# Per-head values and local blending in place of combined value-output weights, in a windowed attention stack on 8 cores

## The edit

Values are now projected for each head by two 512-column products (`value`), copied out by ScalarE (`vcopy`), and a DMA makes a copy moved by one window of 32 partitions (`shift`). `blend` multiplies the values of one head and window with the transposed probabilities, in 128 small products for a full tile, and `out` has 8 products with the output weights. `mix`, `xturn`, `vo`, `vocopy`, `move` and all `fill`, `pad` and `prime` steps are gone. A half of the probabilities is transposed by one instruction. The roots are taken by ScalarE (Sqrt) and a reciprocal and three small VectorE steps behind it. All step lists have a new order.

```diff
 TENSOR_STEPS = [
-    ("pad", 1, 3), ("vo", 2, 2), ("pad", 2, 3), ("prime", 1, 0), ("xturn", 0, 2), ("hid", 0, 3), ("sums", 0, 1),
-    ("pad", 2, 3), ("pad", 1, 3), ("fill", 1, 1), ("nturn", 0, 1), ("pad", 3, 3), ("pad", 1, 3), ("vo", 3, 2),
-    ("down", 0, 3), ("pad", 3, 3), ("pad", 1, 3), ("fill", 3, 0), ("fill", 1, 1), ("project", 0, 0), ("vo", 0, 1),
-    ("mix", 0, 2), ("mix", 2, 2), ("nback", 0, 1), ("mix", 1, 2), ("mix", 3, 2), ("spread", 0, 1), ("pad", 2, 3),
-    ("project", 1, 0), ("score", 0, 1), ("out", 0, 2), ("project", 2, 0), ("mean", 0, 2),
-    ("pad", 1, 3), ("vo", 1, 1), ("var", 0, 2), ("fill", 1, 2), ("project", 3, 0), ("rows", 0, 2),
+    ("score", 0, 2), ("hid", 0, 3), ("value", 1, 1), ("down", 0, 3), ("sums", 0, 1), ("value", 0, 1),
+    ("nturn", 0, 1), ("project", 3, 0), ("blend", 0, 2), ("project", 0, 0), ("nback", 0, 1), ("out", 0, 2),
+    ("spread", 0, 1), ("mean", 0, 2), ("project", 1, 0), ("var", 0, 2), ("project", 2, 0), ("rows", 0, 2),
 ]
 VECTOR_STEPS = [
-    ("flip", 1, 3), ("new", 0, 4), ("split", 0, 2), ("split", 1, 2), ("split", 2, 2), ("split", 3, 2), ("sine", 0, 1),
-    ("keyed", 0, 2), ("cosine", 0, 1), ("sine", 1, 1), ("cosine", 1, 1), ("max", 0, 2), ("lower", 0, 2),
-    ("max", 1, 2), ("lower", 1, 2), ("psum", 0, 2), ("x1", 0, 3), ("inverse", 0, 2), ("sine", 2, 1), ("cosine", 2, 1),
-    ("veps", 0, 3), ("psum", 1, 2), ("gain", 0, 3), ("inverse", 1, 2), ("sine", 3, 1), ("cosine", 3, 1),
-    ("flip", 0, 2), ("gated", 0, 3), ("floor", 0, 1), ("gated", 1, 3), ("gated", 2, 3),
+    ("flip", 0, 2), ("floor", 0, 1), ("recip", 0, 1), ("newton", 0, 1), ("newton", 1, 1), ("newton", 2, 1),
+    ("cosine", 3, 0), ("split", 0, 1), ("split", 1, 1), ("split", 2, 1), ("split", 3, 1), ("sine", 3, 0),
+    ("sine", 0, 0), ("x1", 0, 2), ("cosine", 0, 0), ("keyed", 0, 1), ("veps", 0, 2), ("cosine", 1, 0),
+    ("sine", 1, 0), ("gain", 0, 2), ("sine", 2, 0), ("max", 1, 1), ("lower", 1, 1), ("max", 0, 1), ("lower", 0, 1),
+    ("gated", 0, 2), ("gated", 2, 2), ("gated", 1, 2), ("cosine", 2, 0), ("psum", 1, 1), ("inverse", 1, 1),
+    ("psum", 0, 1), ("inverse", 0, 1), ("new", 0, 2), ("flip", 1, 1),
 ]
 SCALAR_STEPS = [
-    ("zcopy", 2, 2), ("nrows", 0, 1), ("zcopy", 1, 2), ("square", 0, 0), ("zcopy", 3, 2), ("exp", 0, 1),
-    ("square", 1, 0), ("center", 0, 2), ("xsq", 0, 2), ("vocopy", 1, 1), ("exp", 1, 1), ("square", 2, 0),
-    ("bias", 0, 2), ("xcopy", 0, 1), ("square", 3, 0), ("vocopy", 2, 1), ("gelu", 0, 2), ("nevac", 0, 0),
-    ("gelu", 2, 2), ("gelu", 1, 2), ("move", 0, 1), ("move", 1, 1), ("vocopy", 3, 1), ("vocopy", 0, 0),
-    ("zcopy", 0, 1),
+    ("vcopy", 0, 1), ("zcopy", 0, 2), ("nrows", 0, 1), ("square", 3, 0), ("center", 0, 2), ("xsq", 0, 2),
+    ("square", 0, 0), ("square", 1, 0), ("bias", 0, 2), ("gelu", 0, 2), ("gelu", 2, 2), ("gelu", 1, 2),
+    ("exp", 1, 1), ("square", 2, 0), ("exp", 0, 1), ("vcopy", 1, 0), ("nevac", 0, 0), ("nroot", 0, 0),
 ]
 GPSIMD_STEPS = [
-    ("nroot", 1, 1), ("add", 3, 1), ("scale", 0, 1), ("scale", 1, 1), ("pnorm", 0, 1), ("power", 0, 2), ("add", 1, 0),
-    ("pnorm", 1, 1), ("add", 0, 0), ("add", 2, 0), ("nroot", 0, 0),
+    ("add", 1, 1), ("add", 2, 1), ("add", 0, 0), ("power", 0, 2), ("scale", 1, 1), ("scale", 0, 1), ("pnorm", 1, 1),
+    ("pnorm", 0, 1), ("add", 3, 0),
 ]
 SYNC_STEPS = [
-    ("swap", 2, 5), ("swap", 3, 5), ("swap", 0, 4), ("swap", 1, 4),
+    ("swap", 3, 1), ("swap", 2, 1), ("swap", 1, 1), ("swap", 0, 0), ("shift", 0, 1),
 ]
...
-    return [(kind, n, u) for kind, n, u in steps_of if kind not in ("mix", "zcopy") or WIN * n >= first_query(u)]
+    return steps_of
...
-            def load_vo(layer):
-                sync.dma_start(w_vt_sb[:, :, :], w_vt[layer].rearrange("(c p) d -> p c d", p=P)).then_inc(vo_in, 16)
-                sync.dma_start(w_o_sb[:, :, :], w_o[layer].rearrange("(c p) d -> p c d", p=P)).then_inc(vo_in, 16)
+            def load_v(layer):
+                sync.dma_start(w_v_sb[:, layer % 2, :], w_v[layer]).then_inc(v_in, 16)
+
+            def load_o(layer):
+                sync.dma_start(w_o_sb[:, layer % 2, :, :], w_o[layer].rearrange("(c p) d -> p c d", p=P)).then_inc(o_in, 16)
...
+                elif kind == "shift":
+
+                    sp.wait_ge(val_copied.sem, val_copied.all(u, range(2)))
+                    sp.wait_ge(blended.sem, blended.at(u - 2))
+                    sync.dma_start(val_late[WIN:, u % 2, :], val[0:P - WIN, u % 2, :]).then_inc(val_moved, 16)
+                    if tile:
+                        sp.wait_ge(val_copied.sem, val_copied.all(u - 1, range(2)))
+                        sync.dma_start(val_late[0:WIN, u % 2, :], val[P - WIN:, (u - 1) % 2, :]).then_inc(val_moved, 16)
 
...
-                elif kind == "nroot":
-
-                    pool.wait_ge(n_floored.sem, n_floored.at(u))
-                    if n == 0:
-                        pool.wait_ge(n_split.sem, n_split.at(u - 2, SPLIT - 1))
-                    heads = slice(HEADS * n, HEADS * (n + 1))
-                    nc.gpsimd.tensor_tensor(rnorm[:, u % 2, heads], n_x[:, u % 2, heads], minus_half[:, :], ALU.pow).then_inc(n_rooted.sem, 1)
...
+                elif kind == "vcopy":
+
+
+                    act.wait_ge(blended.sem, blended.at(u - 2))
+                    act.wait_ge(val_moved, moved_by(u - 1))
+                    act.wait_ge(valued.sem, valued.at(u, n))
+                    made = ps_r[use_of("r", ("value", n, u))[0] % 2]
+                    nc.scalar.activation(val[:, u % 2, 512 * n:512 * (n + 1)], made, ACT.Copy).then_inc(val_copied.sem, 1)
...
+                elif kind == "nroot":
+
+                    act.wait_ge(n_inverse.sem, n_inverse.at(u - 1))
+                    act.wait_ge(n_floored.sem, n_floored.at(u))
+                    nc.scalar.activation(n_root[:, :], n_x[:, u % 2, :], ACT.Sqrt, scale=ROOT_SCALE ** 2).then_inc(n_rooted.sem, 1)
...
-                elif kind == "move":
-
-                    act.wait_ge(flipped.sem, flipped.at(u, n))
-                    heads = slice(PAIRS * WIN * n, PAIRS * WIN * (n + 1))
-                    for w in range(4):
-                        to = w ^ 1
-                        ins = nc.scalar.activation(pt[WIN * to:WIN * (to + 1), w % 2, heads], pt_away[WIN * w:WIN * (w + 1), heads], ACT.Copy)
-                    ins.then_inc(moved.sem, 1)
                 elif kind == "zcopy":
                     act.wait_ge(attended.sem, attended.at(u - 2))
-                    act.wait_ge(mixed.sem, mixed.at(u, n))
-                    nc.scalar.activation(z[:, u % 2, :, WIN * n:WIN * (n + 1)], ps_z[n // 2].rearrange("p (h n) -> p h n", n=WIN), ACT.Copy).then_inc(z_copied.sem, 1)
-                elif kind == "vocopy" and tile == TT - 1 and layer + 1 < DEPTH:
-
-                    act.wait_ge(attended.sem, attended.at(u - TT))
-                    copy_vo(layer + 1, n, ps_n)
+                    act.wait_ge(blended.sem, blended.at(u))
+                    nc.scalar.activation(z[:, u % 2, :, lo:].rearrange("p c (w n) -> p w c n", n=WIN),
+                                         ps_blend[:, lo // WIN:, :].rearrange("p w (c n) -> p w c n", n=WIN), ACT.Copy).then_inc(z_copied.sem, 1)
                 elif kind == "center":
...
+                elif kind == "recip":
+                    dve.wait_ge(n_rooted.sem, n_rooted.at(u))
+                    dve.wait_ge(n_refined.sem, n_refined.at(u - 1, 2))
+                    nc.vector.reciprocal(n_inv[:, :], n_root[:, :]).then_inc(n_inverse.sem, 1)
+                elif kind == "newton":
+
+                    dve.wait_ge(n_inverse.sem, n_inverse.at(u))
+                    if n == 0:
+                        dve.wait_ge(n_refined.sem, n_refined.at(u - 1, 2))
+                        nc.vector.tensor_tensor(n_sq[:, :], n_inv[:, :], n_inv[:, :], ALU.mult).then_inc(n_refined.sem, 1)
+                    elif n == 1:
+                        dve.wait_ge(n_refined.sem, n_refined.at(u, 0))
+                        nc.vector.scalar_tensor_tensor(out=n_sq[:, :], in0=n_sq[:, :], scalar=-0.5 * ROOT_SCALE ** 3, in1=n_x[:, u % 2, :],
+                                                       op0=ALU.mult, op1=ALU.mult).then_inc(n_refined.sem, 1)
+                    else:
+                        dve.wait_ge(n_refined.sem, n_refined.at(u, 1))
+                        dve.wait_ge(n_split.sem, n_split.at(u - 2, SPLIT - 1))
+                        dve.wait_ge(scaled.sem, scaled.all(u - 2, range(2)))
+                        nc.vector.scalar_tensor_tensor(out=rnorm[:, u % 2, :], in0=n_sq[:, :], scalar=1.5 * ROOT_SCALE, in1=n_inv[:, :],
+                                                       op0=ALU.add, op1=ALU.mult).then_inc(n_refined.sem, 1)
                 elif kind == "split":
 
...
-                    dve.wait_ge(mixed.sem, mixed.at(u - 1, 3))
+                    dve.wait_ge(blended.sem, blended.at(u - 2))
                     dve.wait_ge(p_normed.sem, p_normed.at(u, n))
```

(153 more changed lines are left out.)

41 lines of the change are left out of this document (11 added, 30 removed).

## The program it belongs to

```python
DIM, DEPTH, HEADS, DIM_HEAD, WINDOW = 128, 6, 16, 64, 32
def attn_layer(x, Wqkv, qs, ksc, Wo):
    q, k, v = jnp.split(x @ Wqkv, 3, -1)       # 16 heads of 64 each
    q, k = l2norm(q) * qs, l2norm(k) * ksc     # then rotary position
    ...
    out = local_attention(q, k, v)             # a window of 32 queries sees its own and the previous 32 keys
    return out @ Wo
def ffn_layer(x, g, bln, W1, b1, W2, b2):
    xn = (x - mu) / jnp.sqrt(var + 1e-05) * g + bln
    a, gate = jnp.split(xn @ W1 + b1, 2, -1)
    return a * gelu(gate) @ W2 + b2
for i in range(DEPTH):
    x = attn_layer(shift_tokens(x), ...) + x
    x = ffn_layer(shift_tokens(x), ...) + x
```

## Where the time went without the edit

| engine | busy us | share of span | instructions |
|---|---|---|---|
| TensorE products (PE) | 461.2 | 83% | 5798 |
| TensorE weight loads (PEld) | 366.5 | 66% | 5799 |
| VectorE (DVE) | 344.7 | 62% | 812 |
| ScalarE (ACT) | 287.0 | 52% | 609 |
| GpSimd (POOL) | 295.5 | 53% | 261 |

### Profiler output for the unedited kernel

The page is one execution under the profiler, slowest core; times in us unless marked ns, Lnnn a source line. Parts: engine busy times, 40 slices in busy tenths (PEclk is TensorE's granted clock), DMA queues, the critical chain, the costliest instruction groups (busy, mean ns, idle before and its releaser), DMA issues. The chain is left out here.

```text
span 555.1 us, 14099 instructions; the slowest of 8 cores (547.7 to 555.1 us)
## 1 busy us (share of the span) xinstructions
PE 461.2 (83%) x5798; PEld 366.5 (66%) x5799; DVE 344.7 (62%) x812; ACT 287.0 (52%) x609; POOL 295.5 (53%) x261
## 2 busy tenths in 40 slices
PE   3998987669898798988879888898888888898783
PEld 2653356557687676867768776776767667686662
DVE  3688826567566775767566586755877558574304
ACT  2335542143666646576364656647566475663520
POOL 6001221776854758558484756848568485574101
PEclk9999999879998999999899899999999999897888
DMA  7700000711215112151121611216112111010000
GB/s 145 230 2 1 2 1 31 223 52 50 85 63 183 44 41 96 59 190 40 41 77 58 191 59 39 77 49 199 60 40 77 41 58 53 35 50 3 0 1 15
DMA packets 31549, 38.31 MB, mean 69 GB/s; under 512 B 4014, under 2 KB 20428, under 8 KB 30716
## 3 DMA queue, kind: packets, MB, share of 16 engines
q1 hardware_dynamic: 31484, 37.40, 21.3%
HBM read 18.32 MB, written 0.20 MB: 33 GB/s over the span
## 5 line engine op out<-in xcount | busy, mean ns | idle before, releaser
L508 POOL TENSOR_TENSOR rnorm<-n_x,minus_half 128x16 f32<-128x16 f32 x36 | 104.1, 2907 | 18.5 <-DVE n_x L786 18.4
L778 DVE TENSOR_TENSOR arena<-ps,rot_l 128x512 f32<-128x512 f32 (+1 forms) x144 | 86.2, 641 | 5.4 <-PE ps L1092 4.1
L497 POOL TENSOR_TENSOR prob<-prob,rnorm 128x512 f32<-128x512 f32 x36 | 37.7, 1047 | 96.9 <-DVE prob L808 96.9
L1092 PE MATMUL ps<-xs,w_qk_sb 128*128 128x128 f32 (+1 forms) x576 | 81.5, 286 | 4.5 <-ACT arena L575 4.2
L1092 PEld LDWEIGHTS ps<-xs,w_qk_sb 128*128 128x128 f32 x576 | 72.8, 198 | 10.3 <-issue 6.0
L885 PE MATMUL ps<-ident 128*128 128x128 f32 x464 | 76.6, 302 | 3.4 <-ACT arena L575 2.2
L1168 PE MATMUL ps<-arena,vo 128*128 128x128 f32 (+1 forms) x576 | 71.3, 283 | 4.6 <-issue 2.8
L1168 PEld LDWEIGHTS ps<-arena,vo 128*128 128x128 f32 x576 | 67.6, 196 | 7.6 <-ACT arena L605 3.6
L885 PEld LDWEIGHTS ps<-ident 128*128 128x128 f32 x464 | 63.8, 206 | 10.4 <-issue 5.1
L575 ACT ACTIVATE arena<-ps 128x512 f32<-128x512 f32 (+1 forms) x72 | 40.5, 562 | 51.7 <-DVE arena L778 51.2
L600 ACT ACTIVATE pt<-pt_away 32x256 f32<-32x256 f32 x144 | 59.6, 414 | 2.2
(11 more groups left out here) (143 smaller groups left out, 764.6 us busy)
## 6 DMA issues: line engine op xcount, KB each, us to landing
arena<-arena SPq DMA_DIRECT2D x144, 128.0 KB, 2.1
w_qk_sb<-in_dram SPq DMA_DIRECT2D x6, 1024.0 KB, 6.8
w_vt_sb<-in_dram SPq DMA_DIRECT2D x6, 512.0 KB, 5.5
w_o_sb<-in_dram SPq DMA_DIRECT2D x6, 512.0 KB, 6.8
w_sb<-in_dram SPq DMA_DIRECT2D x6, 341.0 KB
rot<-in_dram SPq DMA_DIRECT2D x1, 768.0 KB, 7.3
w_sb<-in_dram SPq DMA_DIRECT2D x6, 128.0 KB
arena<-in_dram SPq DMA_DIRECT2D x1, 512.0 KB, 5.0
```

What stands on the lines that cost most here:

```text
L497: nc.gpsimd.tensor_tensor(probs, probs, each_head(by), ALU.mult).then_inc(scaled.sem, 1)
L508: nc.gpsimd.tensor_tensor(rnorm[:, u % 2, heads], n_x[:, u % 2, heads], minus_half[:, :], ALU.pow).then_inc(n_rooted.sem, 1)
L778: nc.vector.tensor_tensor(t12[:, n, part, :].rearrange("p (c n) -> p c n", n=P)[:, :, key:], ps_r[use_of("r", ("project", n, u))[0] % 2].r ...
L1092: ins = nc.tensor.matmul(ps_r[at % 2][:, P * j + key:P * (j + 1)], w_qk_sb[:, layer % 2, 4 * n + j, :], xs[:, WIN + P * tile + key:WIN + P ...
```

## Measured

Slower: a run takes 9.2% more time than it did.

The changed kernel takes 611.42 us (609.23 to 612.65) against 560.62 us. The ratio is 1.092, 95% interval 1.085 to 1.100: slower by 9%.

A forecast was written before the change was run, and what follows sets the result against it. Latency was taken to set the pass: a 23.5 us chain plus 1.2 us for lower clock, about 24.7 us; 18 passes 20 us longer, the front saving a few microseconds, gave about 574 us, range 540 to 602.

The forecast's parts named there:

- scores: First part of the pass's latency chain, the score products of a unit: put at 2.0 us.
- softmax, both transposes: Chain part: softmax and both flips, with table loads, gated steps and a reloaded exp on ScalarE: 10.3 us.
- copy, a projection: Chain part behind the blend, a copy and one projection: put at 1.5 us.
- output: Chain part behind the copy and projection, the output products: put at 2.2 us.
- the rest, to the next scores: Chain end: x1 and mean 1.2 us; two projections (1.16 each), variance, root and rows 3.0 us.
- The blend's price: The blend's 256 instructions a pass: 3.2 us, from 96 score instructions in 1.17 us; 3.3 in the chain.
- The clock: TensorE about 70% busy without fills; 9% less clock on some 13 us of path adds 1.2 us a pass.
- What leaves TensorE: Fills 2.2 us a pass, mix 2.9, output products about 2, value-output weights about 1.6; TensorE falls to about 16.4.
- The chain of score, softmax, blend and output: Score and blend of one unit in the same pass, so latency sets it: 23.5 us, no gain.
- The fills: Products nobody reads, in TensorE's list: their removal takes 2.2 us off a pass.

## Review

### Why the prediction was wrong

The forecast was 574 us with a range up to 602; measured were 611.42 us. It had the direction and the place right (the passes, and no net gain from less TensorE work), and the size wrong by a factor of four: a rise of 13 us was forecast, 51 were measured. So the direction came from reasons that make up a quarter of the rise; the rest had no term, or too small a one.

**The main cause** is the number of TensorE instructions in the blend. A full blend is 256 product instructions and as many weight loads. It takes 2.9 us at full clock and in most passes stops for 1.5 to 2.2 us on the way, each time around a fetch of instructions; the lower clock that often follows doubles the time of the projection and the output behind it. With the same columns in half the instructions the kernel took 564.5 us, 47 of the 51 us less.

The means of the 3rd to 16th of the 17 passes on the slowest core, read from the timelines, beside the forecast at full clock (us):

| part of a pass | forecast | changed kernel | same columns, half the instructions |
|---|---|---|---|
| scores | 2.0 | 2.45 | 2.44 |
| softmax, both transposes | 10.3 | 11.38 | 11.03 |
| blend | 3.3 | 4.47 | 1.81 |
| copy, a projection | 1.5 | 1.70 | 2.26 |
| output | 2.2 | 3.22 | 2.53 |
| the rest, to the next scores | 4.2 | 3.69 | 4.13 |
| sum | 23.5 | 26.91 | 24.20 |

Point by point:

- **The blend's price.** It was put at 3.2 us a pass, scaled from the scores' 96 instructions in 1.17 us (that rate gives 3.1). The rate was right: 250 instructions went out from 390.74 to 393.65 us. What was missed is that a rate which holds for 96 or 128 instructions does not hold for 256 with their weight loads. The stops cost 24.0 us from 110 to 500 us, 13 of them at 1.8 us each, in 12 of 14 blends, and they had no place in the sum. This is the first step that failed.
- **The clock.** It was put at 9% less clock and 1.2 us a pass, taken from a stretch where TensorE was 78% busy at 0.89. Measured from 150 to 480 us: 0.79, with TensorE 80% busy. Busy share is no measure of it: the kernel before without its fills was 85% busy from 110 to 500 us and at 0.79 too. From 110 to 520 us the slowest core has 160 us at the lower level, in 25 stretches; 13 of them begin in a blend or within 1 us behind it, 7 behind the 1.7 us wait for the gated rows of the FFN, and 4 behind stops of 2 to 5 us in the scores or the FFN's first products. At half rate and 80% busy that is about 160 x 0.5 x 0.8 = 64 us in 15.4 passes, 4.2 us a pass (an estimate; some of it would have been waits anyway), where the kernel before loses 30.7 x 0.5 x 0.87 = 13 us, 0.8 a pass. By this estimate the term was too small by about 2 us a pass, the second step that failed. In the table it shows in the output, 3.22 us for a forecast 2.2.
- **What leaves TensorE.** A fall to 16.4 us of work a pass was forecast (the terms listed for it add up to 16.8). A pass of the changed kernel has 26.58 us, 5.3 of them idle, so 21.3 busy; less the 4.2 us of low clock that is 17.1. This held. It was worth little, since busy time at half clock and stops took its place: 20.2 us busy before, 21.3 after.
- **The chain of score, softmax, blend and output** was put at 23.5 us a pass at full clock. With half the blend and fills in its place a pass took 23.3 us at a clock of 0.90. So a pass about as long as the forecast chain is what is left without the stops. That this chain is what kept the removed work from bringing a gain is likely from these times; no run isolates it.
- **The fills.** Their removal was treated as 2.2 us a pass saved, against 1.2 us of clock. In the kernel before, taking them out alone cost 55 us (615.32 us). In the changed kernel five of them in a wait gave back 12 us (599.18) and ten took 8 more than none (619.16): their worth depends on where they stand and on what else stops the engine. Without any fills the two structures are within 1%, 615 and 611 us. So the loss may also be told as the fills given up and next to nothing gained; yet the fills that were put into the changed kernel do not bring it to 560, and halving the blend's instructions nearly does.

With half the instructions the pass got 2.7 us shorter by the table, and the blend itself did so by as much: about 1.3 us of issuing (2.9 against 1.6 us) and about as much of stops. The output and the softmax, 1.0 us shorter with the better clock, are made up for by longer waits in the copy and the rest. The forecast also had the softmax 1.1 us too short in the changed kernel; why is left open, and so is how much the stops cost through the clock, since both change together. Open, too, is whether the long stops in the scores come from fetches behind a 1 MB load. The new order of the steps and the roots by Sqrt and reciprocal were part of the change, and no run took either alone; with half the instructions in the blend all the rest of the change together is 4 us from the kernel before (564.5 against 560.6 us).

### What to carry to other kernels

Count the instructions of many small products as well as their time: here a burst of 512 instructions in 2.9 us stopped in the middle wherever a fetch fell well inside it, and twice the columns in half the instructions cost less. Price the removal of fills from a run without them, not from their duration. When waits of 1.5 to 2 us are left in TensorE's list, look at the projections behind them for doubled durations before counting on less work.

### What the runs showed of the hardware

- Instructions come in fetches of 16 KB; 72 of them took 0.8% of 16 engines' 610.5 us, about 1.1 us each. With half the products in the blend TensorE had 4223 instructions and 17 fetches less, 248 instructions for a fetch. So a full blend of 512 instructions is about two fetches' worth. It went out in 2.9 us, and in 128 of 144 blends the engine stopped, for 1.5 to 2.2 us in the passes from 110 to 500 us of the slowest core, until 1.3 to 1.5 us behind the end of the fetch's packet. The Trainium skill (Runtime: NRT & Kernel Launch, Instruction fetch mechanics) says that instructions are refilled in 16 KiB blocks of 256 and that the cost of crossing one is mostly hidden. The size agrees with the 16 KB packets and the 248 instructions; that it is hidden does not hold for these bursts, as the trace shows, and the measurement decides.
- Small products on different parts of the array went out about 12 ns apart, each with its own weight load (250 product instructions in 2.91 us at full clock, 128 of 64 columns in 1.58 us). The Trainium skill (TensorE: Matmul & The Clock Gate, "Wait — 56ns, not 53.3ns?") gives about 25 ns start to start as the least for small products; the tiled products here were closer.
- At the lower clock level, 1.2 GHz, a projection of 8 instructions took 2.02 us, at 2.4 GHz 1.03 to 1.09 us, in both structures. TensorE was 100% busy in such a stretch (6.90 of 6.90 us at 0.51); it had stopped for 1.98 us just ahead of it.
